# A packed sort in a graph kernel: key and companion in one 32-bit word

### What does this kernel compute?

```python
edge_index = jnp.stack([src, dst])          # 25,000 edges, dst sorted
x = _layernorm(x + _L0_gnn_ref(x, gate_w, gate_b, src, dst))        # gate
x = _layernorm(x + _L1_gnn_ref(x, edge_index, W1, ..., b2))         # two attention rounds
x = _layernorm(x + _L2_gnn_ref(x, beta, src, dst))                  # rows grouped by src
x = _layernorm(x + _L3_gnn_ref(x, edge_index, edge_attr_64, ...))   # messages

def _L2_gnn_ref(x, beta, row_index, col_index):
    ...
    att = beta[0] * jnp.sum(xn[row_index] * xn[col_index], axis=-1)
    m = jax.ops.segment_max(att, row_index, num_segments=N)
    ...
    e = jnp.exp(att - m[row_index])
    denom = jax.ops.segment_sum(e, row_index, num_segments=N)
    alpha = e / jnp.maximum(denom[row_index], 1e-16)
    return jax.ops.segment_sum(alpha[:, None] * x[col_index], row_index, num_segments=N)
```

### What was edited?

A key and its companion (15 bits) are joined in one 32-bit word that is compared as a float. Keys from 64768 up get 768 added, and all keys get 256, so that no word is a NaN, an infinity or a denormal; words with the top bit set are negative floats, so large keys come first, in falling order. An exchange is a minimum and a maximum of words; a transpose and the copy behind it move one tile and not two; at the end four operations take the words apart. The padding now sorts to the front, so the cosine stage reads the last 25,000 slots.

```diff
@@ -36,6 +36,8 @@
 W1ROW, W2ROW = D + 5, 2 * D + 4
 NW = W2ROW + 4 + D
 SORT = 32768
+LOW_BITS, SKIP_AT, SKIP, BASE, PAD_KEY = 15, 64768, 768, 256, 129600
+assert EDGES <= 1 << LOW_BITS and ROWS <= PAD_KEY
 FAR = 1 << 20
 SCANS_BETWEEN = 2
 FPS = 16
@@ -905,7 +907,8 @@
 
         SF, SLOT_BITS = SORT // 128, SORT.bit_length() - 1
         F_BITS = SF.bit_length() - 1
-        k_srt, d_srt = ([o1_t[:, k * SF:(k + 1) * SF] for k in part] for part in ((0, 1), (2, 3)))
+        k_srt = [o1_t[:, k * SF:(k + 1) * SF] for k in range(2)]
+        high, high_i = o1_t[:, 2 * SF:3 * SF], o1_t[:, 3 * SF:4 * SF].bitcast(I32)
         s_srt, ki_srt, di_srt = (t[:, :, :].rearrange("p k f -> p (k f)") for t in (att_tmp, att1, att2))
         ki_srt, di_srt = ki_srt.bitcast(I32), di_srt.bitcast(I32)
         gray_i, bits_i = sb("gray_i", [128, SF], I32), sb("bits_i", [128, SF], I32)
@@ -929,7 +932,7 @@
 
         CUTS = [0, STEPS.index(("direct", F_BITS + 1)), STEPS.index(("direct", F_BITS + 4)), len(STEPS)]
         PARTS = list(zip(CUTS, CUTS[1:]))
-        held = [t[:, :, :].rearrange("p k f -> p (k f)") for t in (att1, att2)]
+        held = att1[:, :, :].rearrange("p k f -> p (k f)")
 
         def sort_sp(sp):
             sp.wait_ge(s_sfill, 1)
@@ -938,33 +941,41 @@
                 sp.dma_start(to[FULL:FULL + 1, 0:EDGES - FULL * SF], frm[FULL * SF:EDGES].unsqueeze(0)).then_inc(s_sorting, 16)
 
         def sort_store_sp(sp):
-            sp.wait_ge(s_sorted, len(PARTS))
+            sp.wait_ge(s_sorted, 1)
             for n, frm in enumerate((ki_srt, di_srt)):
                 sp.dma_start(SORTED[n].rearrange("(p f) -> p f", f=SF), frm[:, :]).then_inc(s_sorting, 16)
             sp.wait_ge(s_sorting, 64 + 32)
 
         def sort_fill_dve(dve):
             dve.memset(di_srt[:, :], 0)
-            dve.memset(ki_srt[:, :], FAR).then_inc(s_sfill, 1)
+            dve.memset(ki_srt[:, :], PAD_KEY).then_inc(s_sfill, 1)
 
         def sort_start_dve(dve):
             dve.wait_ge(s_places, 3)
             v.link(dve.tensor_single_scalar(bits_i[:, :], gray_i[:, :], 1, ALU.logical_shift_right))
             v.link(dve.tensor_tensor(gray_i[:, :], gray_i[:, :], bits_i[:, :], ALU.bitwise_xor))
             dve.wait_ge(s_sorting, 64)
-            dve.tensor_copy(d_srt[0][:, :], di_srt[:, :])
-            v.link(dve.tensor_copy(k_srt[0][:, :], ki_srt[:, :]))
+            v.link(dve.tensor_scalar(high, ki_srt[:, :], float(SKIP_AT), float(SKIP), ALU.is_ge, ALU.mult))
+            v.link(dve.scalar_tensor_tensor(high_i, ki_srt[:, :], float(BASE), high, ALU.add, ALU.add))
+            v.link(dve.tensor_single_scalar(high_i, high_i, LOW_BITS, ALU.logical_shift_left))
+            v.link(dve.tensor_tensor(k_srt[0].bitcast(I32), high_i, di_srt[:, :], ALU.bitwise_or))
 
         def sort_resume_dve(dve):
-            dve.tensor_copy(d_srt[0][:, :], held[1])
-            v.link(dve.tensor_copy(k_srt[0][:, :], held[0]))
-
-        def sort_dve(dve, part, to_k, to_d):
+            v.link(dve.tensor_copy(k_srt[0], held))
+
+        def sort_end_dve(dve):
+            both = k_srt[0].bitcast(I32)
+            dve.tensor_single_scalar(di_srt[:, :], both, (1 << LOW_BITS) - 1, ALU.bitwise_and)
+            v.link(dve.tensor_single_scalar(high_i, both, LOW_BITS, ALU.logical_shift_right))
+            v.link(dve.tensor_scalar(high, high_i, float(SKIP_AT + BASE), -float(SKIP), ALU.is_ge, ALU.mult))
+            dve.scalar_tensor_tensor(ki_srt[:, :], high_i, -float(BASE), high, ALU.add, ALU.add).then_inc(s_sorted, 1)
+
+        def sort_dve(dve, part, to):
             now = 0
             for n in range(*part):
                 what, bit = STEPS[n]
                 hand_over = n + 1 < len(STEPS) and STEPS[n + 1][0] == "turn"
-                k0, k1, d0, d1 = (t[:, :] for t in (k_srt[now], k_srt[1 - now], d_srt[now], d_srt[1 - now]))
+                k0, k1 = k_srt[now], k_srt[1 - now]
                 if what == "direct":
                     if bit == 1:
                         v.link(dve.tensor_scalar(bits_i[:, :], bits_i[:, :], 1, None, ALU.bitwise_and))
@@ -974,28 +985,19 @@
                     done = dve.tensor_tensor(k0, k0, s_srt[:, :], ALU.mult)
                 elif what == "turn":
                     dve.wait_ge(s_tout, crossings["dve"])
-                    dve.tensor_copy(k1, bank[0][:, 0:SF])
-                    done = dve.tensor_copy(d1, bank[0][:, SF:2 * SF])
+                    done = dve.tensor_copy(k1, bank[0][:, 0:SF])
                     now = 1 - now
                 else:
-                    k0, k1, d0, d1 = (t.rearrange("p (n two d) -> p n two d", two=2, d=1 << bit) for t in (k0, k1, d0, d1))
-                    swap = s_srt[:, 0:SF // 2].rearrange("p (n d) -> p n d", d=1 << bit)
-                    diff = s_srt[:, SF // 2:SF].rearrange("p (n d) -> p n d", d=1 << bit)
-                    dve.tensor_tensor(swap, k0[:, :, 0], k0[:, :, 1], ALU.is_gt)
-                    v.link(dve.tensor_tensor(diff, d0[:, :, 1], d0[:, :, 0], ALU.subtract))
-                    v.link(dve.tensor_tensor(diff, diff, swap, ALU.mult))
+                    k0, k1 = (t.rearrange("p (n two d) -> p n two d", two=2, d=1 << bit) for t in (k0, k1))
                     dve.tensor_tensor(k1[:, :, 0], k0[:, :, 0], k0[:, :, 1], ALU.min)
-                    dve.tensor_tensor(k1[:, :, 1], k0[:, :, 0], k0[:, :, 1], ALU.max)
-                    dve.tensor_tensor(d1[:, :, 0], d0[:, :, 0], diff, ALU.add)
-                    done = dve.tensor_tensor(d1[:, :, 1], d0[:, :, 1], diff, ALU.subtract)
+                    done = dve.tensor_tensor(k1[:, :, 1], k0[:, :, 0], k0[:, :, 1], ALU.max)
                     now = 1 - now
                 if hand_over:
                     done.then_inc(s_tin, 1)
                     crossings["dve"] += 1
                 else:
                     v.link(done)
-            dve.tensor_copy(to_k, k_srt[now][:, :])
-            dve.tensor_copy(to_d, d_srt[now][:, :]).then_inc(s_sorted, 1)
+            v.link(dve.tensor_copy(to, k_srt[now]))
 
         def sort_pe(pe, part):
             now = 0
@@ -1005,8 +1007,7 @@
                     pe.wait_ge(s_tin, crossings["pe"])
                     for h in range(SF // 128):
                         part = slice(h * 128, h * 128 + 128)
-                        pe.transpose(bank[0][:, part], k_srt[now][:, part], ident[:, :])
-                        ins = pe.transpose(bank[0][:, SF + h * 128:SF + h * 128 + 128], d_srt[now][:, part], ident[:, :])
+                        ins = pe.transpose(bank[0][:, part], k_srt[now][:, part], ident[:, :])
                     ins.then_inc(s_tout, 1)
                 if what != "direct":
                     now = 1 - now
@@ -1283,7 +1284,7 @@
                 dve.wait_ge(s_norms, 16 * J + ALL)
                 dve.tensor_copy(src_place_i, norm_place_src[:, :, 1].bitcast(I32)).then_inc(s_places, 1)
                 sort_start_dve(dve)
-                sort_dve(dve, PARTS[0], held[0], held[1])
+                sort_dve(dve, PARTS[0], held)
 
                 def dots(rows, k, to, chunks):
                     for at in range(chunks[0], chunks[1], 2):
@@ -1645,7 +1646,7 @@
             def _(dve):
                 own_logits(dve)
                 sort_resume_dve(dve)
-                sort_dve(dve, PARTS[1], held[0], held[1])
+                sort_dve(dve, PARTS[1], held)
                 both = (xa[:, :, 0:D], xa[:, :, 0:D])
                 for n, (start, end) in enumerate(groups):
                     dve.wait_ge(s_got[n], got_done(n, 2))
@@ -1826,7 +1827,8 @@
             def _(dve):
                 own_logits(dve)
                 sort_resume_dve(dve)
-                sort_dve(dve, PARTS[2], ki_srt, di_srt)
+                sort_dve(dve, PARTS[2], k_srt[0])
+                sort_end_dve(dve)
                 both = (ha[:, :, 0:D], ha[:, :, D:2 * D])
 
                 def step(i, start):
@@ -1973,8 +1975,8 @@
             @block.sync
             def _(sp):
                 sp.wait_ge(s_outside, 1)
-                load_order(sp, SORTED[0, 0:EDGES], s_ordered)
-                sp.dma_start(col_i[:, :], edges_of(SORTED[1, 0:EDGES])).then_inc(s_ordered, 16)
+                load_order(sp, SORTED[0, SORT - EDGES:SORT], s_ordered)
+                sp.dma_start(col_i[:, :], edges_of(SORTED[1, SORT - EDGES:SORT])).then_inc(s_ordered, 16)
                 x3_sp(sp)
 
             @block.gpsimd
```

### Where does the old version spend its time?

One profiled execution on the slowest core, in us unless ns is written; L12 is line 12 of the kernel. 1 busy time (PEld: TensorE's weight loads), 2 busy tenths in 40 slices (PEclk: granted clock), 3 DMA queues, 4 the chain that ended last, 5 costly groups with the idle time before them and its releaser, 6 DMA issues. The chain is left out here.

```text
span 3838.4 us, 34161 instructions
## 1 busy us (share of the span) xinstructions
PE 1557.6 (41%) x5666; PEld 1281.3 (33%) x5666; DVE 2397.1 (62%) x5448; ACT 1237.8 (32%) x3433; POOL 2309.1 (60%) x2220
## 2 busy tenths in 40 slices
PE   1888888887322135650254200000000005785221
PEld 1888888886222124430121100000000004663221
DVE  5555556656987678767898533333885444558553
ACT  0555555552233135440255322222001004553110
POOL 5777777777740377306760177777206776770777
PEclk9999999999999996555677655555555557776555
DMA  2555555665210134322464255555100006783000
GB/s 50 166 165 166 167 167 178 191 185 155 73 39 29 34 76 129 113 83 62 113 182 135 80 154 153 151 153 153 30 0 17 20 20 184 232 232 95 19 18 17
DMA packets 246930, 420.84 MB, mean 110 GB/s; under 512 B 75727, under 2 KB 83169, under 8 KB 245592
## 3 DMA queue, kind: packets, MB, share of 16 engines
q1 hardware_dynamic: 175930, 354.91, 30.1%
q0 software_dynamic: 70912, 65.07, 8.1%
HBM read 185.19 MB, written 236.81 MB: 110 GB/s over the span
## 5 line engine op out<-in xcount | busy, mean ns | idle before, releaser
L579 PE MATMUL banks<-node_w,x_t 65*125 65x200 f32 x1600 | 553.6, 537 | 0.0
L579 PEld LDWEIGHTS banks<-node_w,x_t 65*125 65x125 f32 x1600 | 516.6, 330 | 4.3
L226 POOL DMA_INDIRECT edge_rows<-x_rows,norm_s x400 | 426.2, 1066 | 141.2 <-issue 121.3
L792 PE MATMUL banks<-ident,cross_in 125*65 125x125 f32 (+4 forms) x26 | 11.2, 430 | 1133.9 <-DVE cross_in L815 744.8
L792 PEld LDWEIGHTS banks<-ident,cross_in 125*65 125x65 f32 (+4 forms) x26 | 3.9, 149 | 1139.4 <-DVE cross_in L815 747.1
L242 POOL DMA_INDIRECT out_dram<-n_out,scat_i x200 | 222.1, 1111 | 148.3 <-DVE n_out L2143 86.3
L242 POOL DMA_INDIRECT x_rows<-r_x,src_scat_i x200 | 223.0, 1115 | 125.4 <-DVE r_x L2037 63.4
L622 DVE TENSOR_REDUCE n_var<-n_sq 125x8 f32<-125x512 f32 x125 | 85.6, 686 | 300.3 <-ACT n_sq L636 300.3
L226 POOL DMA_INDIRECT tops<-norm_rows,src_i x200 | 202.6, 1013 | 72.8 <-issue 70.1
L226 POOL DMA_INDIRECT edge_rows<-x_rows,key_i x200 | 199.5, 998 | 77.4 <-issue 60.7
L242 POOL DMA_INDIRECT norm_rows<-edge_rows,scat_i x200 | 205.3, 1027 | 66.7 <-issue 63.3
(11 more groups left out here) (458 smaller groups left out, 5014.3 us busy)
## 6 DMA issues: line engine op xcount, KB each, us to landing
h_rows<-r_h SPq DMA_DIRECT2D x125, 462.0 KB
x_rows<-r_x SPq DMA_DIRECT2D x125, 241.5 KB
x_rows<-r_x SPq DMA_DIRECT2D x125, 224.0 KB
r_x<-x_rows SPq DMA_DIRECT2D x125, 224.0 KB
x_rows<-n_out SPq DMA_DIRECT2D x125, 224.0 KB
n_in<-in_x_dram SPq DMA_DIRECT2D x100, 224.0 KB
x_mixed_edge_rows<-e_dup SPq DMA_DIRECT2D x50, 448.0 KB
r_x<-x_rows SPq DMA_DIRECT2D x50, 241.5 KB
```

The lines of the kernel that those rows point to most:

```text
L226: g.indirect_dma_start(out=to[:, j, :], out_offset=None, in_=table, in_offset=bass.IndirectOffsetOnAxis(ap=idx[:, j:j + 1], axis=0)).then_ ...
L579: done = pe.matmul(product[h][:, n // 2, n % 2, :], x_t[u][:, at:at + P], node_w[:, :], start=True, stop=True)
L792: pe.transpose(crossings["bank"][0:cols, 0:rows], frm, ident[0:rows, 0:rows]).then_inc(s_tout, 1)
```

### How fast was the old version?

| what | us |
|---|---|
| median of three runs | 3852.58 (3822.3 to 3858.96) |
| the profiled execution's own time | 3840.28 |
| its span | 3838.4 |
| VectorE busy | 2397.1 (62%) |
| GpSimd busy | 2309.1 (60%) |
| TensorE matmul busy | 1557.6 (41%) |
| ScalarE busy | 1237.8 (32%) |

### What was expected?

VectorE was taken to bound the three blocks that hold the sort; gains of about 26, 33 and 66 us sum to 125, off a base between 3840 and 3853, leaving about 3722 us, range 3690 to 3765.

### What happened to the run time?

Change in run time: -3.0%.

The packed kernel takes 3726.38 us (median of four runs, 3718.79 to 3740.54) against 3851.98 us for the kernel before (four runs); the ratio is 0.9697, with a 95% interval of 0.9661 to 0.9732. The difference of the medians is 125.6 us. The two profiled executions differ by 113.3 us.

A forecast was written before the change was run, and what follows sets the result against it.

The forecast's parts named there:

- The price of an exchange: In the sort on VectorE, each of 120 exchanges should take 0.52 us instead of 1.78, removing 1.26 us.
- The gate: 36 exchanges save 45 us, but ScalarE idles only 26.03 us before the first tanh, so about 26 us are gained.
- The first attention: Sort saves some 41 us; the 33rd gather, issued at 1339.55, holds the first group to about 1342: about 33 us gained.
- the groups follow with little slack: In the three blocks holding the sort, each first group waits for its sort part and later groups follow closely.
- The strongest way to a slower kernel: Gather issues stretching from 0.95 to 1.65 us beside VectorE scans, all 400 in both attentions: 280 us back, about 4000 us.
- The second attention: 54 exchanges and eight lighter turns save some 72 us, less 2 for unpacking and 4 for gathers: 66 us gained.
- the 4 us that the prediction took off: In the second attention, 4 us deducted for gathers that the later groups may now meet.
- The sum: Gains of the gate and both attentions together: 125 us, off a base between 3840 and 3853 us.

### Why was the prediction right, and where one term was off?

The main cause: in the kernel before, VectorE ran seven operations per exchange of the bitonic sort, and five of them only carried the companion along. With these five put back into the packed kernel, on idle tiles, the time returned to 3842.79 us (0.9978 of the kernel before); with these five alone left out of the old kernel, it fell to 3734.23 us (0.9683), beside 3726.38 (0.9697) for the packed kernel. The lighter transposes and copies, the falling order of the keys and the packing itself add nothing to the time that these intervals, some 13 to 22 us wide to either side, can tell from zero. On VectorE itself, the sort of the packed kernel takes 9.2 us less than the old sort without the five operations (103.5 and 112.7 us), and none of that arrives at the ends of the blocks (1170.6 and 1168.2 us in all).

**The price of an exchange.** The prediction said 0.52 us after and 1.78 before, from the 0.20 us between the starts of two operations of which neither waits for the other, and the 0.04 us after which an operation starts that waits for the end of the one before. The profile after shows 0.53 us (903.94 to 904.47). That was right.

An exchange operation on 128 elements per partition took 284 to 301 ns in the trace and an operation of two tensors on 256 took 425, so a half-sized operation isn't a half-priced one. The starts of the exchange's two operations lie only 0.21 us apart, as their recorded times overlap. The Trainium skill, "VectorE: DVE Perf Modes", section on the TRN2 errata, says that an operation with SBUF sources pays a fixed cost per instruction, and its table gives 58 cycles plus the elements, at 0.96 GHz; by it, as an estimate, an operation on 128 elements per partition takes 0.19 us. The same section says that this row gives too little for a single operation, and that an fp32 addition of two tensors takes the elements plus 151 cycles: as an estimate, 0.29 us for 128 elements and 0.42 us for 256. The trace agrees with the second rule and not with the table's row.

**The gate: 26 us forecast, 26.7 measured.** The sort's part there became 45.0 us shorter. The prediction capped the gain at ScalarE's idle time of 26.03 us ahead of the first tanh, because ScalarE first copies edge projections that the sort doesn't release. In the profile after, ScalarE goes from the last copy (ends at 984.17) straight into the tanh's table load, and VectorE waits 19.91 us. With 18.35 us of idle copies added on VectorE behind the sort's first part the block took 369.3 us and not 368.6: the cap is shown.

**The first attention: 33 us forecast, 24.0 measured.** This is the term that was mis-sized. The prediction said that the first group could not start much before its gathers had come, about 1342 in the old clock, 33 us earlier than before. That start came as forecast: 42.8 us after the block's beginning (1265.30 to 1308.06), where it had been 77.4 (1297.99 to 1375.40), so 34.6 us earlier. The step that failed is that this was taken as the gain of the whole block, on the premise that the groups follow with little slack. Already in the kernel before, VectorE waited 12.3 to 13.7 us for ScalarE in each of this block's groups from the second on, and now it waits for gathers too. The second group's 40 gathers are issued at GpSimd's pace, and VectorE, done early with the first group, waits 14.34 us for them. The second group begins 98.7 us into the block (1265.30 to 1364.02) and not 118.8 (1297.99 to 1416.82): 20.1 us earlier. Some comes back where VectorE next waits for ScalarE in this group, 8.47 us and not 13.42. An added delay of 18.35 us behind this part of the sort lengthened the block by only 4.1 to 6.6 us, and even these came with gathers that landed later, so a last stretch of the sort of that length is now hidden behind the gathers.

GpSimd itself is slower there than the prediction's rows had it: the second group's 40 gathers took 56.0 us where they had taken 52.4, with a mean issue of 1.10 us and not 1.00, now that VectorE's work on the first group runs beside them. The strongest way to a slower kernel in the prediction rested on this stretching, up to 280 us of it if every gather of the two attentions went from 0.95 to 1.65 us beside VectorE's scans. It exists, but from the first gather to the last the two attentions' gathers took 6.8 us more in all (537.9 to 544.7). Nor are the scans its main place: sorted by the VectorE operation that fills most of an issue's time, the packed kernel's issues took 1.01 us on average beside the scans, 0.95 beside one-input reductions, 0.97 beside the exchanges, and 1.23 and 1.44 beside the groups' multiplications and additions over 512 elements. The 1.65 us that the prediction took its price from stood beside such an addition too, begun at 1066.39 us, 0.03 us after the end of a scan.

The Trainium skill, "GPSIMD Engine Reference", section on key points, says that GpSimd shares its SBUF interfaces with VectorE and contends with VectorE instructions that have two SBUF inputs. The 52.4 and 56.0 us, and the issues beside reductions with one input and operations with two, agree with it in direction; the issues beside the exchanges, which also have two such inputs, stayed at 0.97 us, and no run here separates it from other causes.

**The second attention: 66 us forecast, 65.6 measured.** The sort's part became 72.9 us shorter (118.3 to 45.4, the unpacking included); the second group then waits 3.90 us for gathers, close to the 4 us that the prediction took off. That it agrees to 0.4 us is partly luck: in two other executions with the same code in this block the stretch took 380.5 and 377.7 us and not 382.6, and in them the gain is 67.8 and 70.6 us.

**The sum.** The three blocks gave 116.3 us in the profiled pair where 125 were forecast; the 9 us are the first attention's. The measured medians differ by 125.6 us all the same, with 103 to 131 us inside the interval, so the medians can't tell 116 from 125. The stretches that the change doesn't shorten account for part of the looseness: over six profiled kernels the cosine block ran from 993.7 to 1004.3 us and the message block from 646.7 to 664.9, with no link to the order of the keys (cosine 998.2 and 1004.3 in the old order, 993.7 to 1003.6 in the new). So the mechanism was right in all three blocks, one term was too large by 9 us, and that 3722 came within 5 us of 3726.38 is in part luck.

### What carries over to other kernels?

A short serial stretch at the head of a pipelined block is worth what the next wait leaves of it: the sort lost 160.4 us, and 116.3 arrived, because ScalarE's older work took 18 us of it in the gate, and gathers that GpSimd issues at its own pace most of the rest (18 us in the first attention and up to 7 in the second). To price such a change, ask for the first unit of work, and then for the second and third too, when their inputs come if the engine is early; the start of the first unit alone overstated one block by 9 us. Where a sort or a scan carries a payload through compare and exchange, joining key and payload in one word that the engine can compare removes instructions; here an operation on 128 elements per partition took about 0.29 us and one on 256 took 0.425, so at this size the count of instructions weighs more than the elements in them.

### What did the runs show of the hardware that was not expected?

The profile can show a granted TensorE clock of 1.00 where TensorE works at the pace that goes with 0.50. From 100 to 880 us TensorE is busy for about nine tenths of the time and the code is the same in both kernels. The clock stands at 1.00 (2.4 GHz) there before and at 0.50 (1.2 GHz) in the packed kernel, first before, then after (us, busy time and count by engine, granted clock, DMA share, GB/s):

```profile
100.00:880.00 780.00, 700.11 (x2354) 664.32 (x2352) 456.49 (x963) 431.64 (x1179) 585.63 (x578) 1.00 0.58 173
```

```profile
100.00:880.00 780.00, 691.88 (x2332) 656.33 (x2330) 459.38 (x974) 429.55 (x1173) 587.02 (x578) 0.50 0.59 174
```

Yet the largest group of matmuls took the same in both (from 100 to 800 us; min, median and max in ns), again before and after:

```profile
L579 PE MATMUL banks<-node_w,x_t x1409: 537/537/542, 99.6 to 800.0; 65*125 65x200 f32 x177
```

```profile
L581 PE MATMUL banks<-node_w,x_t x1407: 332/537/542, 99.7 to 799.9; 65*125 65x200 f32 x176
```

The minimum of 332 ns in the packed kernel shows that these matmuls do follow the clock. Its clock stands at 1.00 up to 104 us and at 0.50 from there; 16 of these matmuls take 2.87 us at the first level and 5.54 at the second:

```profile
99.06 2.87 PE L581 MATMUL banks<-node_w,x_t 65*125 65x200 f32 x16
...
108.19 5.54 PE L581 MATMUL banks<-node_w,x_t 65*125 65x200 f32 x16
```

In the kernel before, the same 16 take 5.54 us from the first time on, at a clock that the profile gives as 1.00:

```profile
90.58 5.54 PE L579 MATMUL banks<-node_w,x_t 65*125 65x200 f32 x16
```

So the 1.00 of this stretch is not borne out by the pace. In the three profiled executions with such a stretch the clock stands at 1.00 without a break until its first fall, at about 1465, 1345 and 1412 us; whether it was granted till then, or is only what the profile gives ahead of the first change it has recorded, stays open. To know the clock of a stretch, look at the pace of a matmul of known size beside the column.

This also goes with the 6.0 us by which the stretch before the sort differs between the two kernels. In the two executions in which three groups of 16 matmuls ran at the faster pace, the 1,600 matmuls of this form were busy for 545.6 and 545.7 us and the stretch ended at 896.7 and 897.5 us; with one group partly at that pace these were 551.5 and 900.8 us; and with none, 553.6 to 553.7 and 901.4 to 902.7. The kernel before is of the last kind and the packed one of the first, so these 6.0 us belong to the execution and not to the change.
